# Moving the input loads of a transformer block to another DMA queue, with two PSUM pairs instead of four in the projection

**Profiler page.** How to read it: one execution, slowest core, us unless ns; L and a number is a source line. 1 busy time by engine, 2 the same in 40 slices (tenths; PEclk the granted TensorE clock), 3 DMA queues, 4 the chain that set the end, 5 groups by cost and what they waited for, 6 DMA issues and landing times.

```text
span 2101.7 us, 20596 instructions; the slowest of 8 cores (2080.9 to 2101.7 us)
## 1 busy us (share of the span) xinstructions
PE 1340.9 (64%) x5502; PEld 465.9 (22%) x5502; DVE 924.0 (44%) x1742; ACT 939.4 (45%) x1079; POOL 44.7 (2%) x84
## 2 busy tenths in 40 slices
PE   0057666577657770277743999757999557776692
PEld 0012111111111110011111444312444212222230
DVE  1138760835585344664437444444444440303123
ACT  2278887488838880088840112353211550101011
POOL 0000000000000000010000000000000000000000
PEclk9998887688868885588866999968999878888796
DMA  6779960136715788727506333432444335667662
GB/s 186 224 236 323 325 207 1 61 111 201 196 65 167 217 208 232 202 83 213 166 21 157 65 75 76 107 106 75 96 96 96 107 122 154 166 180 213 160 201 82
DMA packets 371458, 314.02 MB, mean 149 GB/s; under 512 B 296593, under 2 KB 298641, under 8 KB 369298
## 3 DMA queue, kind: packets, MB, share of 16 engines
q1 hardware_dynamic: 339712, 234.97, 42.2%
q10 hardware_dynamic: 23186, 48.38, 6.6%
q0 software_dynamic: 8448, 29.37, 3.7%
HBM read 161.49 MB, written 83.89 MB: 117 GB/s over the span
## 4 chain that ended last, share of the span: by engine, by line
PE 43%; ACT 15%; DMA 13%; DVE 11%; SPq 9%; issue 7%; ACTq 2%; DVEq 1%; POOLq 0%
PE ps L84 43%; ACT A L84 14%; SPq L84 9%; DVE A L84 7%; DMA wdt_sb<-wdqT_s 3%; DMA A<-wg 2%; DVE ln_sb L84 2%; DMA wtstage<-wdq_s 2%; DMA A<-wqkv 2%; ACTq L84 2%; DVE h L84 1%; DMA A<-wu 1%; DMA wgq_s<-A 1%; DMA wdqT_s<-wtstage 1%; DVE scg L84 1%
## 5 line engine op out<-in xcount | busy, mean ns | idle before, releaser
L84 PE MATMUL ps<-A,A 64*128 64x512 bf16 (+1 forms) x2048 | 530.5, 434 | 209.4 <-ACT A L84 178.0
L84 ACT ACTIVATE A<-ps,cst_sb 128x1024 bf16<-128x1024 f32 (+1 forms) x544 | 551.6, 1119 | 239.6 <-PE ps L84 201.0
L84 PE MATMUL ps<-wg_sl,xqT 128*128 128x512 bf16 x1024 | 266.8, 408 | 114.8 <-DVE h L84 100.0
L84 PE MATMUL ps<-wdt_sb,hqT 128*128 128x512 bf16 x1024 | 252.7, 410 | 107.7 <-DMA wdt_sb<-wdqT_s 49.5
L84 PEld LDWEIGHTS ps<-A,A 64*128 64x128 bf16 (+1 forms) x2048 | 125.6, 106 | 612.7 <-issue 609.5
L84 ACT ACTIVATE A<-ps,scg 128x512 f32<-128x512 f32 x128 | 87.9, 687 | 331.5 <-PE ps L84 309.5
L84 DVE SCALAR_TENSOR_TENSOR h<-ps,scu,A 128x512 bf16<-128x512 f32 x128 | 96.1, 750 | 216.6 <-ACT A L84 212.3
L84 DVE TENSOR_SCALAR A<-A,wsc 128x1024 f32<-128x1024 f32 x96 | 72.3, 753 | 206.6 <-DMA A<-wg 95.7
L84 PEld LDWEIGHTS ps<-wdt_sb,hqT 128*128 128x128 bf16 x1024 | 103.7, 103 | 256.7 <-issue 157.6
L84 PEld LDWEIGHTS ps<-wg_sl,xqT 128*128 128x128 bf16 x1024 | 104.1, 103 | 254.2 <-issue 148.1
L84 DVE TENSOR_SCALAR A<-A 128x1024 f32<-128x1024 f32 (+1 forms) x208 | 144.3, 694 | 31.6 <-DVE A L84 18.0
(11 more groups left out here) (66 smaller groups left out, 696.3 us busy)
## 6 DMA issues: line engine op xcount, KB each, us to landing
A<-wg SPq DMA_DIRECT2D x64, 512.0 KB, 5.6
A<-wu SPq DMA_DIRECT2D x64, 512.0 KB, 5.8
A<-wd SPq DMA_DIRECT2D x64, 512.0 KB, 5.9
wdt_sb<-wdqT_s SPq DMA_DIRECT2D x128, 256.0 KB, 3.3
hq_s<-h ACTq DMA_DIRECT2D x16, 1024.0 KB, 3.9
A<-x SPq DMA_DIRECT2D x16, 512.0 KB, 6.8
xt_s<-A POOLq DMA_DIRECT2D x16, 512.0 KB, 3.6
A<-xt_s ACTq DMA_DIRECT2D x16, 512.0 KB, 3.2
```

What stands on the lines that cost most here:

```text
L84: ins = getattr(eng, meth)(*args, **kw)
```

**Old kernel.**

| | us |
|---|---|
| time, median of 3 runs | 2104.15 (2099.21 to 2104.36) |
| profiled execution: its time | 2104.76 |
| its span, slowest core (core 4) | 2101.7 |
| spans of the 8 cores | 2080.9 to 2101.7 |
| TensorE busy | 1340.9 (64%) |
| VectorE busy | 924.0 (44%) |
| ScalarE busy | 939.4 (45%) |

**Task.**

```
def attn(x):                      # w_qkv, w_proj in 8 groups of channels
    qkv = grouped_linear(x, w_qkv, None)
    q, k, v = split(qkv)          # 16 heads of 64
    a = softmax((q * 64**-0.5) @ k.T)
    return grouped_linear(a @ v, w_proj, b_proj)
def bitlinear(x, w):              # x rounded to 127 steps of its row maximum,
    ...                           # w to -1, 0, 1 times its mean magnitude
x = layernorm(x + attn(x))
x = layernorm(x + bitlinear(silu(bitlinear(x, w_gate)) * bitlinear(x, w_up), w_down))
```

**Modification.** In the input stage the loads of x are issued from ScalarE's queue instead of SyncE's, the first four ahead of the loop and the load of tile i+4 in the turn of tile i, behind a wait for the `xt_s` store of tile i. The stores to `xbf_s` are issued from SyncE's queue instead of ScalarE's. In the scores, only the third bank pair waits for the projection's additions to be done. In the projection, two pairs of PSUM banks take turns instead of four.

```
+    def emit_xload(i):
+        p4 = i % 4
+        if i >= 4:
+            wait("scalar", f"s_xts{p4}", 16 * (i // 4))
+        dma("scalar", xslot(i), x_d[i * 128:(i + 1) * 128, :], f"s_x{p4}")
+
+    for i in range(min(4, T)):
+        emit_xload(i)
     for i in range(T):
         p4 = i % 4
         par = i % 2
         xst = xslot(i)
         xbst = A14[:, par * 1024:(par + 1) * 1024]
-        if i >= 4:
-            wait("sync", f"s_xts{p4}", 16 * (i // 4))
-        nn = dma("sync", xst, x_d[i * 128:(i + 1) * 128, :], f"s_x{p4}")
+        nn = 16 * (i // 4 + 1)
         wait("scalar", f"s_x{p4}", nn)
         wait("scalar", "c_bpb", 1)
...
         em("vector", "tensor_add", xst, xst, bpb[:, :], inc=("c_xa", 1))
-        wait("scalar", "c_xc", i + 1)
-        dma("scalar", xbf_s[i * 128:(i + 1) * 128, :], xbst, f"s_xbf{par}")
+        wait("sync", "c_xc", i + 1)
+        dma("sync", xbf_s[i * 128:(i + 1) * 128, :], xbst, f"s_xbf{par}")
         wait("gpsimd", "c_xa", i + 1)
         dma("gpsimd", xt_s[i * 128:(i + 1) * 128, :], xst, f"s_xts{p4}")
+        if i + 4 < T:
+            emit_xload(i + 4)
         if i >= 1 and _w2_next[0] < 8:
             emit_w2(_w2_next[0])
             _w2_next[0] += 1
...
                 if b3 == 6:
                     wait("tensor", "c_wsc", c("c_wsc"))
-                wait("tensor", "c_radd", c("c_radd"))
+                    wait("tensor", "c_radd", c("c_radd"))
                 em("tensor", "matmul", bank(b3),
...
             for g in range(8):
-                gp = g % 4
-                bA = (ps[:, 3584:3712], ps[:, 3200:3328],
-                      ps[:, 0:128], ps[:, 512:640])[gp]
-                bB = (ps[:, 2560:2688], ps[:, 2048:2176],
-                      ps[:, 1024:1152], ps[:, 1536:1664])[gp]
-                wait("tensor", "c_radd", base_radd + 2 * (g - 3))
+                gp = g % 2
+                bA = ps[:, 3584:3712] if gp == 0 else ps[:, 3200:3328]
+                bB = ps[:, 2560:2688] if gp == 0 else ps[:, 2048:2176]
+                wait("tensor", "c_radd", base_radd + 2 * (g - 1))
                 em("tensor", "matmul", bA,
```

**Outcome.** Run time went up by 2.2%.

| | before | changed |
|---|---|---|
| time, median | 2103.79 us (2099.21 to 2110.83, 10 runs) | 2149.89 us (2144.96 to 2171.25, 9 runs) |
| ratio | | 1.0222, 95% interval 1.0193 to 1.0251 |
| first Q/K/V eviction on ScalarE, profiled core 4 | 121.27 us | 158.80 us |
| the same, mean of the 8 cores | 119.4 us | 160.5 us |
| last output store issued, mean of the 8 cores | 2086.7 us | 2135.1 us |

What follows compares the result with a forecast made beforehand. ScalarE's queue order was taken to pace the input stage. Terms -20 + 6 + 66 + 15 = +67 us, taken as +62 for overlap, with -7 us from earlier exps gave about +55: 2159 us, between 2128 and 2180 us.

Steps and rivals of the forecast that it cites:

- Main cause: Input stage, tiles 0 to 11: ScalarE waits for the addition and `xt_s` store landing, about 5.5 us, 12 times, 66 us.
- The delay reaches the end: Attention and all later stages follow the Q/K/V evictions, so a delay in the input stage reaches the end in full.
- The x wait removed: Input stage: ScalarE's wait of 16.91 us for an x load and smaller ones go, some 20 us less.
- The late first loads: Input stage start: the four early loads stand behind the bias copies, so the first cast moves some 6 us later.
- The weight turns: Input stage: first weight load queues behind a 512 KB load, about 2 us, 8 times, less a like amount from lower contention.
- The `xbf_s` stores behind transposes: Near the input stage's end: these stores stand behind transposes on SyncE's queue, about 15 us more.
- The projection stays bound by VectorE: Projection: additions take 0.72 us a group, a pair of matmuls 0.29 us, so two pairs of banks suffice.
- 7 us from earlier scores and exps: Block boundaries: first two scores and exps run under the last additions, about 2.3 us at each of three, -7 us.

**Why the prediction was right.**

The forecast of 2159 us against 2149.89, slower, was right in direction and in its main mechanism; terms of its sum were off in both directions.

- **Main cause, as predicted: ScalarE, which paces the input stage, was made to wait for the `xt_s` store of a tile before it could issue the x load of four tiles later.** I had counted 5.5 us in each of 12 tiles, 66 us; the trace has 61.0 us. With 16 staging slots, so that ScalarE needs no such wait, the kernel took 1.0015 (1.0000 to 1.0031) of the time before instead of 1.0222, and the evictions started at 120.1 us instead of 160.5. With the same loads and waits moved to GpSimd's queue it took 1.0004 (0.9986 to 1.0023). Two other things that the change brought, weight loads that share a queue with the 512 KB loads and `xbf_s` stores behind transposes, were still in place with the 16 slots, so they are not what made the kernel slower. The Trainium skill, "DMA: Bandwidth & Descriptors", section "Anatomy of one DMA — SWDGE (gpsimd) path", puts some 2.0 us of a DMA down to a fixed cost, mostly the receipt of its write; the shortest store to `xt_s` here took 2.9 us to land, which is longer.
- **The delay reaches the end: right.** I had taken every delay of the first Q/K/V eviction to come out at the end in full. It was 41.2 us at the first eviction and 40.6 us at the first projection, means over the cores, and nothing later took it back.
- **The x wait removed: right.** Predicted were 20 us less; ScalarE's waits for x went from 21.3 to 1.4 us, and the 1.4 stand ahead of its first cast.
- **The late first loads: wrong sign.** I had added 6 us because the loads stand behind the bias copies. They were issued from 7.07 us, before the copies had run, instead of 1.06. ScalarE's wait for the bias matmul fell from 10.0 to 7.0 us, and the first cast came at 10.76 instead of 12.44: 1.7 us less on the profiled core, 0.5 in the mean of the 8 cores. Why the bias row came earlier is not shown.
- **The weight turns: mis-sized.** These are the eight stretches in which ScalarE fetches and casts two weight tiles. I had let the wait behind the large load and the lower contention cancel. Counted from the DMA issue just ahead of the first weight load, the eight turns took 56.5 us against 66.6 before. It fits that the slower stage left the DMA engines less busy, 51% in the first 160 us against 69% in the first 119 before; no run changed that alone.
- **The `xbf_s` stores behind transposes: mis-sized.** Predicted 15 us, measured 12.9 against 3.2 before, 9.7 us more. With ScalarE's store waits gone this term grew to 29.3 us (16 slots) and 24.8 (x loads on GpSimd's queue), more than the waits for x had given back.
- The sum by measured terms, on the profiled core: 61.0 for the store waits, less 21.3 for x, less 1.7 for the first cast (the 1.4 of x wait that is left is in it), less 10.1 for the turns, plus 9.7 for `xbf_s` is 37.6 us, and the first eviction came 37.5 us later. Predicted were 67, taken as 62.
- **The projection stays bound by VectorE: right.** I had said that two pairs of banks feed its additions as well as four. They took 23.09 us before and 23.16 in the changed kernel, in the first projection.
- **7 us from earlier scores and exps: the step that failed.** I had let the first exps of the next block start 2.3 us earlier, under the last additions, at three boundaries. That looked at the banks and TensorE's wait alone. ScalarE issues an `xt_s` reload behind the last addition and ahead of the exps, which left 0.3 us at the first boundary. With that reload moved away the exp came 1.3 us earlier than before, not 2.3: with two pairs the last projection matmul itself is issued only one group before the end. With only the score and projection edits on the kernel before, the time was 1.0026 (1.0009 to 1.0044): no gain, and slightly slower.
- **Missing from the sum:** some 4 us between the first two projections (means of the cores), where VectorE's weight quantization waited for its own stores, 15.6 us against 2.2 on the profiled core. I had counted on attention alone to set the pace here. It did in the profile before, where the projection waited for the row sums of attention, but the quantization had ended only 1.7 us ahead of them, so that little more sufficed to make it the one that ends last. In the changed kernel, on the same core, the projection followed the end of the quantization without a wait. What stays open is whether two pairs cause it: two pairs alone gave 1.0020 (0.9998 to 1.0041), and the kernel before itself took up to 4 us more for this stretch on one core when it was profiled again.

So the total, 55 predicted and 46 measured, is closer than its terms, and that is luck: an excess of 21 us at the start (62 for 41) met a gain of 7 us that was not there and a loss of 4 us that was not seen.

**What to carry to other kernels.**

A DMA issue with a wait ahead of it belongs on a queue whose engine has nothing to pace: with the same store wait on ScalarE the input stage ended 41 us later in a kernel of 2104 us, and on GpSimd no loss could be measured. In a trace such a wait hides in the idle time before the engine's next busy instruction, under that one's name; the start of the queued DMA issue behind it tells how much was the earlier wait. Before counting on an earlier start, list every wait in program order on each engine of the chain, DMA issues included.

**What was not expected of the hardware.**

- Two neighbouring cores that reached a DMA-bound stretch within 0.7 us of each other both took 226 to 228 us for it, where the others took 215 to 220. It was seen on three couples in three kernels; the cause is not shown. Such couples also took 10 us or more above the median of the other cores in 9 of 49 executions of the kernel before.
- The bias row came later when the loads of x were issued just ahead of it. The matmul that reads it released ScalarE at 9.0 to 11.2 us on the 8 cores with four 512 KB loads issued from 1.06 us and the bias row at 1.51, and at 7.0 to 8.6 us in the changed kernel, where they come later. With the loads issued from GpSimd's queue at 1.59, just behind the bias row, it was 7.0 to 9.0 us. Whether order or queue decides is not shown.
